# Layer 0's first norm: statistics of one tile on ScalarE, biases on GpSimd, weight pairs issued together, and the late transposes by DMA

**Profiler page.** The page is one execution under the profiler, slowest core; times in us unless marked ns, Lnnn a source line. Parts: engine busy times, 40 slices in busy tenths (PEclk is TensorE's granted clock), DMA queues, the critical chain, the costliest instruction groups (busy, mean ns, idle before and its releaser), DMA issues.

```text
span 1172.2 us, 15354 instructions; the slowest of 8 cores (1170.6 to 1172.2 us)
## 1 busy us (share of the span) xinstructions
PE 1152.0 (98%) x5480; PEld 529.7 (45%) x5480; DVE 551.2 (47%) x707; ACT 259.5 (22%) x323; POOL 131.0 (11%) x241
## 2 busy tenths in 40 slices
PE   4999999999999999999999999999999999999998
PEld 3444444444444444444444444444444444444444
DVE  5255111555656663225566884011134445555565
ACT  4222211122123111112212733533110110110110
POOL 3112111111111111111011122220000000000000
PEclk9999999999999999999999999999999999999999
DMA  9885844655664865545553589994000105355756
GB/s 214 208 138 96 193 74 71 106 110 100 110 114 69 164 129 74 81 88 97 112 107 55 89 123 154 159 149 117 1 18 19 37 19 115 77 125 114 137 122 176
DMA packets 88074, 124.82 MB, mean 106 GB/s; under 512 B 39744, under 2 KB 44096, under 8 KB 88000
## 3 DMA queue, kind: packets, MB, share of 16 engines
q0 software_dynamic: 31104, 65.03, 36.7%
q1 hardware_dynamic: 56896, 58.81, 20.0%
HBM read 159.47 MB, written 20.97 MB: 154 GB/s over the span
## 4 chain that ended last, share of the span: by engine, by line
PE 97%; DVE 1%; DMA 1%; ACT 1%; issue 0%; POOL 0%; SPq 0%; DVEq 0%; ACTq 0%; POOLq 0%
PE PS L156 96%; DMA S<-xtok 1%; PE PS L276 0%; ACT S L265 0%; DVE S L160 0%; DVE BN L242 0%; DVE BN L243 0%; DVE S L874 0%; POOL MV L253 0%; ACT S L286 0%; POOL S L127 0%; PE PS L843 0%; PE PS L842 0%; DVE MV L245 0%; DVE S L267 0%
## 5 line engine op out<-in xcount | busy, mean ns | idle before, releaser
L156 PE MATMUL PS<-S 128*128 128x512 bf16 x5264 | 1136.5, 378 | 2.3 <-DVE S L283 1.3
L156 PEld LDWEIGHTS PS<-S 128*128 128x128 bf16 x5264 | 513.8, 98 | 615.2 <-issue 3.7
L160 DVE TENSOR_TENSOR S<-S,PS 128x512 bf16<-128x512 bf16 x96 | 66.0, 688 | 183.6 <-PE PS L156 170.8
L369 ACT ACTIVATE S<-PS 128x512 bf16<-128x512 f32 x96 | 57.3, 597 | 244.5 <-PE PS L156 209.4
L814 ACT ACTIVATE S<-PS,CB 128x2048 bf16<-128x2048 f32 x16 | 31.5, 1967 | 225.0 <-DVE CB L812 206.0
L160 DVE TENSOR_TENSOR S<-S 128x512 f32<-128x512 f32 (+2 forms) x60 | 62.9, 1048 | 6.5 <-DVE S L532 0.3
L810 DVE TENSOR_REDUCE CB<-PS 128x1 f32<-128x1024 f32 x32 | 39.2, 1225 | 55.3 <-PE PS L843 33.4
L711 DVE SCALAR_TENSOR_TENSOR S<-S,PS 128x1024 f32<-128x1024 f32 x16 | 19.5, 1221 | 84.2 <-PE PS L156 83.9
L432 ACT ACTIVATE S<-PS 128x512 bf16<-128x512 f32 x32 | 19.1, 597 | 173.2 <-PE PS L156 173.2
L127 POOL DMA_DIRECT2D S<-wg x48 | 27.9, 581 | 257.3 <-PE PS L156 229.0
L761 DVE CAST S<-PS 128x512 bf16<-128x512 f32 x32 | 22.1, 692 | 47.2 <-PE PS L156 46.1
(11 more groups left out here) (73 smaller groups left out, 411.1 us busy)
## 6 DMA issues: line engine op xcount, KB each, us to landing
S<-wg POOLq DMA_DIRECT2D x48, 256.0 KB, 5.7
S<-wu POOLq DMA_DIRECT2D x48, 256.0 KB, 6.4
S<-wd POOLq DMA_DIRECT2D x16, 768.0 KB, 8.1
S<-xtok SPq DMA_DIRECT2D x16, 512.0 KB, 10.4
S<-xt SPq DMA_DIRECT2D x16, 512.0 KB, 16.0
x1s<-S SPq DMA_DIRECT2D x16, 512.0 KB, 3.2
S<-x1s SPq DMA_DIRECT2D x32, 256.0 KB, 5.7
out<-S SPq DMA_DIRECT2D x31, 256.0 KB, 3.8
```

Of the source, the lines that this page charges most:

```text
L156: ins = te.matmul(dst, l, r, start=(i == 0), stop=(i == n - 1))
L160: return DVE.did(ve.tensor_mul(o, a, b))
L369: at = ACT.did(se.activation(sil, ps(bg), AF.Silu, scale=1.0 / 127.0))
```

**Starting point.**

| what | value |
|---|---|
| time, median of 3 | 1173.85 us |
| the profiled execution: its own time / span | 1173.38 us / 1172.2 us (slowest of 8 cores) |
| PE busy | 1152.0 us (98%) |
| DVE / ACT / POOL busy | 551.2 / 259.5 / 131.0 us |
| share of PE in the chain that ended last | 97% |
| DMA share, 10 to 20 us / 20 to 30 us / 80 to 100 us | 1.03 / 1.00 / 0.47 |
| `wg` loads issued in 0 to 260 us, issue to landing | 8.9 us (median of 24) |
| DMA transposes of layer 1 (2048 columns), issue to landing | 4.4 us (median of 16) |
| TensorE's granted clock | 1.0 on every core |

**Task.**

```python
# x: (8, 2048, 1024) float32, one batch entry per core
xn = layernorm(x)                          # mean and variance over 1024, eps 1e-5
z  = sigmoid(xn @ Wz.T + bz); ht = xn @ Wh.T + bh
s  = scan(h_t = (1 - z_t + 1e-8) * h_(t-1) + z_t * ht_t)
g  = silu((silu(xn @ (wg/127).T) * (xn @ (wu/127).T)) @ (wd/127).T)   # hidden 3072
x  = x + s * g
xn = layernorm(x)                          # layer 1
s  = softmax((q / 32) @ k.T) @ v           # q, k, v = xn @ W_qkv.T
r  = sigmoid(mix_r(xn) @ W_r.T); k = mix_k(xn) @ W_k.T
x  = x + s * silu(r * (relu(k)**2 @ W_v.T))
```

**Change tried.**

- Tile 2's mean and sum of squares come from two ScalarE passes with `accum_out` in place of VectorE's `bn_stats`/`bn_aggr`; its negated mean over 32 lies in one spare column.
- The bias `-mean * rstd` of a norm done on ScalarE is computed on GpSimd (`ln0_bias`) and no longer on VectorE.
- The first two weight pairs are issued one right behind the other; the later two at other points.
- A tile's PSUM copy can stand apart from its transpose (`ln0_copy`); the copies of tiles 0, 1 and 3 are VectorE's, that of tile 2 ScalarE's.
- Tiles 4, 6 and 7 are transposed between the gate and the up matmuls of a unit (`mid`).
- Tiles 8 to 15 are transposed by DMA from SBUF to SBUF (`ln0_dma`), on SyncE's queue, one tile in two steps of `late0`: 16 steps where there were 10. The loads of `xt` for half 0, issued when `late0` is empty, come that much later.

```diff
@@ -234,6 +234,7 @@
         xn_tok = {}
         xnb_free = [None] * 4
         xfree = {}
+        nb_tok, tr_tok = {}, {}
 
         def ln0_stats(i):
             DVE.after(xk_tok[i])
@@ -244,31 +245,47 @@
             DVE.after(t)
             ln0_tok[i] = DVE.did(ve.bn_aggr(MV[:, i * 2:i * 2 + 2], b))
 
+        def ln0_stats_act(i):
+
+            x, m = x_tile(i), MV[:, 60:61]
+            junk = bf(XRK + (i % 4) * 1024, 1024)
+            ACT.after(xk_tok[i])
+            t = ACT.did(se.activation(junk, x, AF.Identity, scale=-1.0 / (32 * D), accum_out=m))
+            ACT.after(t)
+            ln0_tok[i] = ACT.did(se.activation(junk, x, AF.Square, scale=1.0 / 32, bias=m,
+                                               accum_out=MV[:, i * 2 + 1:i * 2 + 2]))
+
         def ln0_rstd(i, n=1):
             var = MV[:, i * 2:(i + n) * 2].rearrange("p (t k) -> p t k", k=2)[:, :, 1:2]
             rs, half = [MV[:, o:o + n].rearrange("p (t k) -> p t k", k=1) for o in (32 + i, 56)]
-            POOL.after(ln0_tok[i + n - 1])
+            POOL.after(*[ln0_tok[q] for q in range(i, i + n)])
             t = POOL.did(nc.gpsimd.tensor_scalar(rs, var, EPS_LN, None, ALU.add))
             POOL.after(t)
             t = POOL.did(nc.gpsimd.tensor_tensor(rs, rs, half, ALU.pow))
             for q in range(i, i + n):
                 ln0_tok[q] = t
 
+        def ln0_bias(i, act=False):
+
+            m, f = (MV[:, 60:61], 32.0) if act else (MV[:, i * 2:i * 2 + 1], -1.0)
+            POOL.after(ln0_tok[i])
+            nb_tok[i] = POOL.did(nc.gpsimd.tensor_scalar(MV[:, 48 + i:49 + i], m, MV[:, 32 + i:33 + i], f,
+                                                         ALU.mult, ALU.mult))
+
         def ln0_norm(i, act=False):
 
             xb = bf(XRK + (i % 4) * 1024, 1024)
             mean, rstd, nb = MV[:, i * 2:i * 2 + 1], MV[:, 32 + i:33 + i], MV[:, 48 + i:49 + i]
-            DVE.after(ln0_tok[i], xnb_free[i % 4])
             if act:
-                t = DVE.did(ve.scalar_tensor_tensor(nb, mean, -1.0, rstd, ALU.mult, ALU.mult))
-                ACT.after(t, xnb_free[i % 4])
+                ACT.after(nb_tok[i], xnb_free[i % 4])
                 t = ACT.did(se.activation(xb, x_tile(i), AF.Identity, scale=rstd, bias=nb))
             else:
+                DVE.after(ln0_tok[i], xnb_free[i % 4])
                 t = DVE.did(ve.tensor_scalar(xb, x_tile(i), mean, rstd, ALU.subtract, ALU.mult))
             ln0_tok[i] = t
             xfree[i] = t
 
-        def ln0_transpose(i, dve=False):
+        def ln0_transpose(i, dve=False, copy=True):
             xb = bf(XRK + (i % 4) * 1024, 1024)
             PE.after(ln0_tok[i])
             b = bank()
@@ -276,6 +293,12 @@
                 ins = te.transpose(psb(b)[:, c * 128:(c + 1) * 128], xb[:, c * 128:(c + 1) * 128], ident[:])
             t = PE.did(ins)
             xnb_free[i % 4] = t
+            tr_tok[i] = (b, t)
+            if copy:
+                ln0_copy(i, dve)
+
+        def ln0_copy(i, dve=False):
+            b, t = tr_tok[i]
             h, off = i // 8, (i % 8) * 128
             dst = chunks(bf(XN + h * 8192, 8192), 8)[:, :, off:off + 128]
             if dve:
@@ -298,57 +321,69 @@
 
         ln0_stats(0)
         ln0_rstd(0)
+        ln0_bias(0)
         POOL.after(xk_tok[1])
         w_pair()
+        w_pair()
+        ln0_norm(0, True)
+        ln0_transpose(0, True, False)
+        keep_warm(24)
         ln0_stats(1)
         ln0_rstd(1)
-        ln0_norm(0, True)
-        ln0_stats(2)
-        ln0_rstd(2)
-        w_pair()
+        ln0_bias(1)
+        ln0_stats_act(2)
         ln0_norm(1, True)
-        ln0_transpose(0)
-        keep_warm(10)
+        ln0_transpose(1, True, False)
+        keep_warm(4)
         ln0_stats(3)
-        ln0_rstd(3)
+        ln0_copy(0, True)
+        ln0_rstd(2, 2)
+        ln0_bias(2, True)
         w_pair()
         ln0_norm(2, True)
-        ln0_transpose(1)
+        ln0_norm(3)
+        ln0_transpose(3, True, False)
+        ln0_copy(1, True)
+        ln0_copy(3, True)
+        ln0_transpose(2)
         keep_warm(10)
-        ln0_norm(3)
         ln0_stats(4)
         ln0_rstd(4)
-        w_pair()
-        ln0_transpose(2)
-        ln0_transpose(3, True)
-        keep_warm(12)
+        ln0_bias(4)
+        ln0_norm(4, True)
         ln0_stats(5)
         ln0_rstd(5)
-        ln0_norm(4, True)
-        ln0_stats(6)
-        ln0_rstd(6)
+        ln0_bias(5)
+        w_pair()
+
 
         def span1_a():
             ln0_norm(5, True)
+            ln0_stats(6)
+            ln0_rstd(6)
+            ln0_bias(6)
+
+        def span1_b():
+            ln0_transpose(5)
+            ln0_norm(6, True)
             ln0_stats(7)
             ln0_rstd(7)
-            ln0_transpose(4)
-            ln0_norm(6, True)
-
-        def span1_b():
-            ln0_norm(7)
-            ln0_transpose(5)
-            ln0_transpose(6)
-
-        early0 = [span1_a, span1_b, lambda: ln0_transpose(7, True), lambda: None]
+
+        early0 = [span1_a, span1_b, lambda: ln0_norm(7), lambda: None]
+        early0_mid = [None, lambda: ln0_transpose(4), lambda: ln0_transpose(6), lambda: ln0_transpose(7, True)]
+
+        x_sem = sems("s_xt", 4)
+
+        def ln0_dma(i):
+            SYN.after(ln0_tok[i])
+            dst = chunks(bf(XN + 8192, 8192), 8)[:, :, (i % 8) * 128:(i % 8 + 1) * 128]
+            xn_tok[i] = xnb_free[i % 4] = dma_t(dst, bf(XRK + (i % 4) * 1024, 1024), x_sem[i % 4])
+
 
         late0 = collections.deque()
-        for i in range(8, NT, 4):
-            late0.append(lambda i=i: [ln0_stats(q) for q in range(i, i + 4)])
-            late0.append(lambda i=i: (ln0_rstd(i, 4), [ln0_norm(q) for q in range(i, i + 4)]))
-            late0.append(lambda: None)
-            late0.append(lambda i=i: [ln0_transpose(q) for q in range(i, i + 2)])
-            late0.append(lambda i=i: [ln0_transpose(q) for q in range(i + 2, i + 4)])
+        for i in range(8, NT):
+            late0.append(lambda i=i: (ln0_stats(i), ln0_rstd(i)))
+            late0.append(lambda i=i: (ln0_norm(i), ln0_dma(i)))
 
 
         hs_free = collections.deque([None] * 4)
@@ -358,7 +393,7 @@
         def xn_span(h, c, s):
             return S[:, XN + h * 8192 + c * 1024 + s * 512:XN + h * 8192 + c * 1024 + (s + 1) * 512]
 
-        def gate_up(h, m, s, k):
+        def gate_up(h, m, s, k, mid=None):
             PE.after(w_tok[k])
             bg = bank()
             mm = mms(ps(bg), [(w_tile(k, c), xn_span(h, c, s)) for c in range(NC8)])
@@ -368,6 +403,8 @@
             ACT.after(mm, hs_free.popleft())
             at = ACT.did(se.activation(sil, ps(bg), AF.Silu, scale=1.0 / 127.0))
             bank_free[bg] = at
+            if mid:
+                mid()
             PE.after(w_tok[k + 1])
             bu = bank()
             mm = mms(ps(bu), [(w_tile(k + 1, c), xn_span(h, c, s)) for c in range(NC8)])
@@ -595,7 +632,7 @@
                     for i in range(8 * h + 4 * s, 8 * h + 4 * s + 4):
                         PE.after(xn_tok[i])
                 first = h == 0 and n < 8
-                mm = gate_up(h, m, s, k)
+                mm = gate_up(h, m, s, k, early0_mid[n] if first and n < 4 else None)
                 if first and n < 4:
                     early0[n]()
                 if first and n == 3:
```

**After the run.** The kernel needs nearly the same time, 0.27% less.

The changed kernel takes 1170.73 us, the median of 13 runs, against 1173.85 us of the kernel before (13 runs beside them). The ratio is 0.9973, 95% interval 0.9964 to 0.9981: 3.1 us or 0.27% faster, within 0.5%.

A forecast was written before the change was run, and what follows sets the result against it. The prediction took TensorE as the bound, 1152 of 1172.2 us busy at full granted clock. Gains of 3.56 + 1.5 + 0.6 = 5.7 us gave 1168.2 us, range 1166.0 to 1171.5.

The forecast's parts named there:

- first term: Late transposes: four pairs for tiles 8 to 15, 0.89 us each, leave TensorE, winning 3.56 us.
- no new wait: Late tiles: the DMA transposes that replace TensorE's were expected to add no wait, since half 1 wants their output far later.
- about half: Late tiles: the DMA share claimed for the time where the DMA transposes fall.
- Second term: Start: earlier norms, statistics off VectorE and faster copies bring the first gate matmul, at 20.75 us, 1.5 us earlier.
- the four copies end near 19.3 us: 1.5 us earlier: Start: end of the four tile copies, from following the new order with durations of 0.69 us on VectorE against 1.02 on ScalarE.
- Third term: First units, 20.70 to 34.50 us: about half of TensorE's 1.19 us idle time goes, 0.6 us.
- norms further ahead: First units: earlier norms, with transposes in the middle of a unit, should remove about 0.6 us of TensorE idle time.
- the engines are full: Start: the DMA engines are full from 10 to 30 us, part of the argument for a slower result.
- The rival: Start and first units: two weight pairs at once cost some 7 us, about 1178 us; chance 0.05 of slower by over 0.5%.

**Why the prediction's time was in its range, and two of its three terms were not there.**

The forecast was 1168.2 us (1166.0 to 1171.5) as a sum of three gains: 3.56 us from transposes that leave TensorE, 1.5 us from an earlier first matmul, 0.6 us from less idle time in the first units. Measured were 1170.73 us against 1173.85, a gain of 3.1 us where 5.7 were forecast. The time lies inside the range because the first term alone gives 1170.3 us and the range was wide enough to hold that; with two terms at nothing, the hit is partly luck.

**The main cause is the first term alone.** Putting only the late transposes on DMA, with start and units as they were, took 1170.76 us; the new start and units without it took 1173.99 us, beside 1173.78 us for the kernel before. The four runs make a square:

| | late tiles on TensorE | late tiles by DMA |
|---|---|---|
| old start and units | 1173.78 us | 1170.76 us |
| new start and units | 1173.99 us | 1170.73 us |

The late tiles are worth 3.0 us in the upper row and 3.3 us in the lower. The new start and units change the time by +0.2 and -0.03 us; on the mean over all cores, by +0.6 and +0.1 us. They did not gain.

**First term: 3.56 us, right.** It was read from the timeline, where two tiles' transposes held the matmuls behind them by 0.89 us. (A unit is the gate and the up matmuls of one span of 512 tokens.) Between the start of the fifth unit and a fixed matmul near 834 us, mean of eight cores, the time fell from 797.7 to 794.2 us with that part alone, 3.5 us. In the kernel before, TensorE has no wait from 58 to 135 us either, only four blocks of 16 transposes, each 0.89 us; in the changed kernel they are gone:

```profile
57.66 77.65 PE L156 MATMUL PS<-S 128*128 128x512 bf16 x352
```

That no new wait would come was right too, though the DMA engines were busier than the "about half" it was argued from: 0.71 in mean from 69 to 170 us on the slowest core. A DMA transpose landed 6.2 us after its issue (median of 8; 4.4 us for the larger ones in layer 1), the last was issued at 167 us, and half 1, which reads them, comes after all of half 0. The later issue of the `xt` loads, from 168 us in place of 109, is waited for by no matmul. Past 40 us matmuls waited for weights on one core of eight, 0.3 us, where before they did on three (0.2, 0.3 and 0.9 us).

**Second term: the first matmul 1.5 us earlier, wrong.** The step that failed is "the four copies end near 19.3 us: 1.5 us earlier". On the slowest core the three copies on VectorE did end at 19.13 us, but tile 2's, on ScalarE, ended at 20.68, and the gate waits for all four. The 1.5 us also set copies against a gate: before the change the last copy ended at 20.50 us, so copies that end at 19.3 are 1.2 us earlier. The working had moved operations between engines, had not followed tile 2 through its wait for tile 3, and had let the loads come as they were wanted. On the eight cores the first gate matmul began at 19.1 to 20.8 us before (mean 19.7) and at 18.9 to 21.5 us after (mean 20.2). Half of that 0.5 us is a later start of tile 3's statistics, half a longer chain from there: 7.4 to 7.5 us to the gate on every core, 7.1 to 7.2 before. Three things were missed.

- The base was one core. The page shows the slowest core, whose 20.75 us was the latest start of the eight; the other seven had 19.1 to 19.9 us.
- The load of tile 3 sets its statistics. They began at 12.4 us (mean of eight) before, when VectorE had just finished tile 2's, and at 12.7 us after, when it had waited for the load; on the slowest core that wait was 4.11 us, on the others 1.0 to 3.1. Taking tile 2's statistics off VectorE freed time in which there was nothing to do. Holding the second pair of weight loads (one gate, one up tile) back until tile 3 had landed left that at 12.3 us, so it is hardly those weights that delay the tile. The rows, slowest core before and after:

```profile
13.54 0.69 DVE L242 BATCH_NORM_STATS2 BN<-S 128x6 f32<-128x512 f32 x1
```
```profile
13.62 0.69 DVE L243 BATCH_NORM_STATS2 BN<-S 128x6 f32<-128x512 f32 x1 [4.11 <-DMA S<-xtok]
```

- Tile 2's power was tied to tile 3's, and tile 2 then took the longer way, 1.24 us norm and 1.02 us copy on ScalarE against 0.81 and 0.69 us on VectorE. Its copy, 19.66 to 20.68 us on the slowest core, became the last before the first matmul; on every core it ended 1.1 to 1.6 us after the last copy on VectorE, and on seven of eight the gate began 0.4 us behind it (on the eighth it waited for its weights). Untying it won nothing (1171.22 us), though in that kernel tile 3's norm came to stand behind another copy, so how much time the tie costs is not settled.

**Third term: 0.6 us less idle in the first units, wrong.** The step that failed is "norms further ahead". In fact tile 6's norm stands behind tile 5's copy on ScalarE, and tile 7's behind a product on VectorE that waits for an up matmul. Every core waited 0.93 us for the one and 0.27 us for the other, where before it waited once, 0.7 to 1.1 us, for tile 6's. The slowest core before and after:

```profile
29.94 0.61 PE L276 MATMUL PS<-ident,S 128*128 128x128 bf16 x8 [1.14 <-ACT S L265]
```
```profile
33.68 0.61 PE L293 MATMUL PS<-ident,S 128*128 128x128 bf16 x8 [0.93 <-ACT S L281]
...
38.01 0.61 PE L293 MATMUL PS<-ident,S 128*128 128x128 bf16 x8 [0.27 <-DVE S L284]
```

From the first gate to the fifth unit it took 17.2 us before, 18.3 after, and 16.7 with the old order put back into the changed kernel (profiled executions, mean of cores). With the old order both waits went and the fifth unit began 1.9 us earlier; the mean over all cores and executions fell by 0.4 us, but the slowest core, which is what counts, gained nothing: the ratio to the kernel before was 0.9976, against 0.9973 for the changed kernel. Five of eight cores then waited 0.9 us or more for weights at 51 to 54 us. Those are issued at 41 to 42 us on the slowest core, behind the loads of tiles 8 to 15, and are not there 10 to 12 us later. So by this one run the new order costs a little on the average core, and the slowest core gets nothing of it because loads hold it there.

**Loads stand behind the start, in part shown and in part argued.** Shown is that in the changed kernel tile 3's load sets when its chain begins, and that an earlier gate meets a wait for the up weights. Before the change six of eight cores began their first up matmul at 21.7 to 22.2 us, waiting 0.3 to 1.0 us for its weights, whether the gate began at 19.1 or 19.8 us. In the changed kernel the core that began its gate earliest, at 18.88 us, waited longer for its first up weights than all but one:

```profile
18.88 1.89 PE L156 MATMUL PS<-S 128*128 128x512 bf16 x8 [1.00 <-DVE BN L244]
21.87 3.61 PE L156 MATMUL PS<-S 128*128 128x512 bf16 x16 [1.11 <-DMA S<-wu]
```

The DMA share on the slowest core is 1.03 from 10 to 20 us and 1.09 from 20 to 28 before the change, 0.95 and 1.04 after; after the change it is 0.70 and 0.83 in the two stretches from 10 to 14 us, while VectorE waits for tile 3, so "the engines are full" does not by itself explain that wait. The Trainium skill (DMA: Bandwidth & Descriptors, Queues, rings and completion order) says that an engine takes turns between the queues that have work for it, packet by packet. The trace agrees as far as it shows: the first weights, issued at 10 us, land 9 to 13 us later, and on the slowest core after the change the queue of the x tiles takes 65% of the engines' time and that of the weights 30% from 10 to 20 us, 8% and 96% from 20 to 28. No experiment took bytes away from the start, so that fewer bytes would make it earlier was not tried.

**The clock.** On two cores of the profiled execution the first 24 matmuls took 7.3 and 7.4 us (the missing record counted) where another core took 5.3. TensorE had been idle for 1.3 to 1.7 us ahead of tile 3's transpose, and the granted clock fell to 0.5, the lower of its two levels (1.2 GHz), until 24 to 25 us. Cores with a mean clock under 0.9985, 13 of 88, took 1169.2 us on average and the others 1168.6. With the start as before and only the late tiles changed it was 1 of 48, and with 18 more small matmuls in the idle time none of 88, but the time of that kernel was 1171.72 us. So the new start lets the clock fall and filled idle time keeps it. That this costs time at the end is not shown: keeping the clock won nothing, and in the kernel with tile 2 untied the 13 cores of 72 with such a clock were the shorter ones (1168.8 against 1169.3 us). It is not what the expected gain was lost to. The Trainium skill (TensorE: Matmul & The Clock Gate, Part 1) says that the clock gate has only these two levels; the rows of 1.00 and 0.50 agree.

**The rival.** The strongest way to a loss was two weight pairs at once that slow tiles and each other by 7 us, for about 1178 us (its own figures, 3.56 us won and 7 lost, give 1177.3). It did not come. With the pairs together three cores waited 0.7 to 1.5 us for the first up weights; with the second held back three waited 0.2 to 0.6 us, but one waited 1.8 us for the first gate weights, and the two kernels take 1170.73 and 1171.01 us. A DMA transpose that delayed a weight load was not seen either.

**What to carry to other kernels.**

Work taken off the engine that is busy for 98% of the span pays at its price in the timeline (3.56 us read, 3.5 us measured over that stretch, 3.0 to 3.3 us over the whole). A start where the DMA engines are nearly full is different: before an operation there is moved to another engine, ask when its load lands and when the next load is wanted, because each wait that is removed shows the load behind it, here once at 22 us and again at 54 us. Follow each tile to its last step, and a tile that is moved to another engine also through what it is now tied to: here three tiles of four were ready earlier, and the fourth, which ended on ScalarE 1.1 to 1.6 us behind them, kept that from counting. Read the start on all cores and not on the slowest alone, and when a change has two halves, run each half alone.

**What was not expected of the hardware.**

- The granted clock fell to 0.5 on two cores after idle times of 1.7 us (0.9 us before it) and 1.3 us (1.5 us before it) and stayed there for about 7 us. A third core fell at 16 us and was back at 1.00 by 20 us, about when its first gate matmul began. One kernel thus has cores that differ by 2 us in the same 24 matmuls.
- A granted clock of 1.00 near the start is not always full speed. Core 1, with idle times of 2.0 and 1.3 us, shows 1.00 throughout, yet its ten small matmuls ahead of the gate took as long as those of core 0 at a granted 0.50, and nearly twice those of core 2. So it had not fallen but not yet risen, and the clock counts above see falls only. Timeline of PE in the changed kernel, cores 0, 1 and 2:

```profile
19.30 1.27 PE L320 MATMUL PS<-ident 128*128 128x128 bf16 x10
```
```profile
19.68 1.27 PE L320 MATMUL PS<-ident 128*128 128x128 bf16 x10
```
```profile
17.17 0.72 PE L320 MATMUL PS<-ident 128*128 128x128 bf16 x10
```

- A DMA transpose of one tile of 1024 columns landed 6.2 us after its issue, later than the 4.4 us of one with 2048 columns in layer 1, where the DMA engines are less busy (0.37 in mean from 870 to 1130 us against 0.71 from 69 to 170).
